# Attention output of a cross-attention + mixture-of-experts kernel: turned by VectorE in 32 x 32 blocks instead of by TensorE, and divided by GpSimd

**Trace summary.** The page is one execution under the profiler, slowest core; times in us unless marked ns, Lnnn a source line. Parts: engine busy times, 40 slices in busy tenths (PEclk is TensorE's granted clock), DMA queues, the critical chain, the costliest instruction groups (busy, mean ns, idle before and its releaser), DMA issues.

```text
span 737.8 us, 19461 instructions
## 1 busy us (share of the span) xinstructions
PE 686.1 (93%) x5967; PEld 482.5 (65%) x5967; DVE 583.4 (79%) x1535; ACT 521.9 (71%) x1211; POOL 471.0 (64%) x817
## 2 busy tenths in 40 slices
PE   2689999999999999999999999999778999999995
PEld 1456666666666656666666666665467888888784
DVE  6789999999899889989989988998347544466566
ACT  3278988989888888888898888877631355554440
POOL 3676777766877768778777787762542046565552
PEclk9999999999999999999999999999998999999997
DMA  5666544444546463444545445442282345688774
GB/s 158 183 184 199 154 132 138 132 137 145 176 141 190 137 189 125 154 144 144 167 133 155 139 154 161 125 143 91 66 280 99 106 137 168 216 257 280 228 230 145
DMA packets 97146, 118.81 MB, mean 161 GB/s; under 512 B 12820, under 2 KB 81303, under 8 KB 97048
## 3 DMA queue, kind: packets, MB, share of 16 engines
q1 hardware_dynamic: 89684, 100.16, 44.3%
q0 software_dynamic: 6864, 16.93, 6.5%
q10 hardware_dynamic: 500, 0.49, 0.3%
HBM read 76.87 MB, written 42.11 MB: 161 GB/s over the span
## 4 chain that ended last, share of the span: by engine, by line
PE 57%; DVE 14%; issue 12%; ACT 7%; DMA 4%; another core or an unknown queue 0%; SPq 0%; POOL 0%; DVEq 0%; ACTq 0%; POOLq 0%
PE bank_st L1586 9%; PE bank_o L1386 8%; PE bank_st L1462 8%; PE bank_s L1401 8%; DVE M L1167 8%; PE bank_s L1604 5%; PE bank_st L1364 4%; ACT Pr L835 4%; DMA QK<-Mt 3%; PE bank_b L1443 2%; PE bank_s L1371 2%; PE bank_b L1478 2%; PE bank_b L1574 1%; PE bank_a L1574 1%; DVE work L1223 1%
## 5 line engine op out<-in xcount | busy, mean ns | idle before, releaser
L1167 DVE TENSOR_REDUCE M<-bank_s 128x2 f32<-128x512 f32 x512 | 340.2, 681 | 40.2 <-PE bank_s L1401 36.3
L835 ACT ACTIVATE Pr<-bank_st 128x512 f32<-128x512 f32 x503 | 291.4, 595 | 28.2 <-PE bank_st L1462 22.6
L1401 PE MATMUL bank_s<-QK 72*128 72x256 bf16 x1024 | 189.5, 275 | 10.1 <-DMA QK<-parts 6.6
L1462 PE MATMUL bank_st<-QK 98*128 98x256 bf16 x1006 | 194.0, 274 | 3.9 <-DMA QK<-Mt 2.5
L1386 PE MATMUL bank_o<-Pr,wide 128*32 128x256 f32 x2048 | 137.8, 384 | 0.5 <-ACT Pr L835 0.5
L1462 PEld LDWEIGHTS bank_st<-QK 98*128 98x128 bf16 x1006 | 81.6, 97 | 75.5 <-ACT Pr L835 29.0
L771 POOL DMA_INDIRECT results<-Pr,ids_out x79 | 78.6, 995 | 81.3 <-issue 43.8
L1401 PEld LDWEIGHTS bank_s<-QK 72*128 72x128 bf16 x1024 | 95.3, 98 | 38.7 <-DVE M L1167 14.8
L739 POOL TENSOR_TENSOR work<-turned,tab 128x256 f32<-128x256 f32 x62 | 45.7, 737 | 86.2 <-ACT turned L801 84.0
L1586 PE MATMUL bank_st<-QK,xn 128*128 x316 | 82.4, 383 | 0.8 <-issue 0.6
L694 POOL DMA_INDIRECT slots<-ring,slot x64 | 64.3, 1005 | 29.0 <-issue 13.0
(11 more groups left out here) (178 smaller groups left out, 1095.3 us busy)
## 6 DMA issues: line engine op xcount, KB each, us to landing
QK<-parts SPq DMA_DIRECT2D x127, 288.0 KB
parts<-parts_sb SPq DMA_DIRECT2D x64, 192.0 KB, 2.4
wide<-slots SPq DMA_DIRECT2D x79, 130.0 KB
ctx_kv<-ctx_dram SPq DMA_DIRECT2D x64, 128.0 KB, 2.7
xT_all<-results SPq DMA_DIRECT2D x14, 512.0 KB
QK<-w_gu SPq DMA_DIRECT2D x8, 512.0 KB
parts<-parts_sb SPq DMA_DIRECT2D x31, 128.0 KB, 2.7
X<-x_dram SPq DMA_DIRECT2D x7, 512.0 KB, 5.3
```

The lines of the kernel that those rows point to most:

```text
L835: nc.scalar.activation(Pr[k][:], bank_of_scores(at.r, k)[:], ACT.Exp, scale=SCALE).then_inc(s_exp, 1)
L1167: nc.vector.tensor_reduce(M[:, c, 2 * ORDER[k]:2 * ORDER[k] + 2], bank_s[S_BANK[c][k]][:].rearrange("p (a s) -> p a s", a=2), AX.X, ALU.ma ...
L1401: last = nc.tensor.matmul(bank_s[S_BANK[at.mod(2)][k]][:, T * t:T * t + T], Q[c][0:KR, ORDER[k], P * t:P * t + P], K[c][0:KR, ORDER[k], :] ...
L1462: last = nc.tensor.matmul(bank_of_scores(at.r, k)[:, T * s:T * s + T], K[c][0:MROW + 2, ORDER[k], P * s:P * s + P], Q[c][0:MROW + 2, ORDER ...
```

**Starting point.**

| | before |
|---|---|
| median of 3 runs | 722.09 us |
| span of the profiled execution | 737.8 us |
| TensorE busy | 686.1 us (93%) |
| VectorE busy | 583.4 us (79%) |
| ScalarE busy | 521.9 us (71%) |
| GpSimd busy | 471.0 us (64%) |

**Computes.**

```python
# per batch b of 64: x[b] and c[b] are 64 channels x 256 positions; 8 heads of 8 channels
q, k, v = heads(proj(layernorm(x), Wq, bq)), heads(proj(c, Wk, bk)), heads(proj(c, Wv, bv))
q, k = rotary(q), rotary(k)                        # both 256 x 8 per head
scores = q @ k.T / sqrt(8)                         # 256 x 256 per head
out = softmax(scores, axis=-1) @ v                 # 256 x 8 per head
x = x + Wo @ out.as_64_channels_by_256 + bo
x = x + moe(layernorm(x))                          # 4096 rows, 16 experts, the best 2, and a shared expert
```

**Modification.** The product by the values stays as it was. VectorE now transposes `bank_o` straight into `O`, 32 x 32 block by block, in slot 3, and takes the reciprocals from `O` in slot 4. GpSimd multiplies `O` by them into `On`, ahead of its product by the sines for the rotary embedding. VectorE transposes `On` into `OT` by blocks, once for two batches, in slot 6 of even steps. The copies of ScalarE and the transposes of TensorE on this way are gone. Since the rows of `OT` now stand in another order (32 for each pair of heads: 16 of the one batch, 16 of the other), Wo comes from a tile `w_o` of its own, filled by one memset and eight small transfers at step 0. `prob` and `gate` of the router have tiles of their own, and waits of TensorE for `bank_a` and `bank_b` on the removed work are dropped.

```diff
+                if at.r == 0:
+                    sp.wait_ge(s_zero, 11)
+                    for q in range(4):
+                        for b in range(2):
+                            row = 32 * q + 16 * b
+                            sp.dma_start(w_o[row:row + 16, C * b:C * b + C],
+                                         w6[16 * q:16 * q + 16, 5, :]).then_inc(s_wo, 16)
...
                 if at.r == -2:
                     split_maxima(at)
+                if at.has(-1):
+                    wait(pool, s_rc, at.value(1, 0))
+                    if at.mod(2, -1) == 0:
+                        wait(pool, s_OT, at.pairs(-1))
+                    nc.gpsimd.tensor_tensor(
+                        by_batch(On)[:, :, at.mod(2, -1)], by_head(O)[:, :, :, 0:D],
+                        rden[:].rearrange("p (q g o) -> p q g o", g=2, o=1).to_broadcast([P, T // 32, 2, D]),
+                        ALU.mult).then_inc(s_On, 1)
                 if at.has(6) and at.r >= -4:
...
-                    if k == 2 and at.has(-1):
-
-                        wait(act, s_PV, at.value(2, 0))
-                        wait(act, s_T1, at.value(1, -1))
-                        nc.scalar.activation(O[:], bank_o[:, 0:T], ACT.Copy).then_inc(s_Oe, 1)
...
-                    if k == 7 and at.r % 2 == 0 and at.has(-2):
-
-                        wait(act, s_BT, at.pairs(-2, add=1))
-                        wait(act, s_WO, at.pairs(-2))
-                        nc.scalar.activation(OT[:], bank_b[:, 0:T], ACT.Copy).then_inc(s_BTe, 1)
...
-                    if k == 5 and at.has(-1):
-                        o = bank_a[:, 0:T].rearrange("p (a j e) -> p a j e", a=2, e=32)[:, :, :, 0:2 * D + 2]
-                        o = o.rearrange("p a j (g e) -> p a j g e", g=2)
-
-                        wait(dve, s_T1, at.value(1, 0))
-                        wait(dve, s_On, at.value(1, -1))
-                        nc.vector.reciprocal(rden[:].rearrange("p (a j g) -> p a j g", a=2, g=2),
-                                             o[:, :, :, :, D]).then_inc(s_rc, 1)
-                        wait(dve, s_rc, at.value(1, 0))
...
-                        nc.vector.tensor_tensor(
-                            On[at.odd_pair(-1)][:, :, C * half:C * half + C]
-                            .rearrange("p a (j g e) -> p a j g e", g=2, e=D), o[:, :, :, :, 0:D],
...
+                    if k == 3 and at.has(-1):
+
+                        wait(dve, s_PV, at.value(2, 0))
+                        wait(dve, s_On, at.value(1, -1))
+                        nc.vector.transpose(O[:], bank_o[:, 0:T]).then_inc(s_Oe, 1)
+                    if k == 4 and at.has(-1):
+                        wait(dve, s_Oe, at.value(1, 0))
+                        nc.vector.reciprocal(rden[:].rearrange("p (q g) -> p q g", g=2),
+                                             by_head(O)[:, :, :, D]).then_inc(s_rc, 1)
+                    if k == 6 and at.r % 2 == 0 and at.has(-2):
+
+                        wait(dve, s_On, at.value(1, 0))
+                        wait(dve, s_WO, at.pairs(-2))
+                        nc.vector.transpose(OT[:], On[:]).then_inc(s_OT, 1)
...
-                    if k == 4 and at.has(-1):
-
-                        wait(pe, s_Oe, at.value(1, 0))
-                        held(at, bank_a, (s_tme, at.value(1, 2), NB))
...
-                        for t in range(2):
-                            last = nc.tensor.transpose(bank_a[:, P * t:P * t + P], O[:, P * t:P * t + P], ident[:])
-                        last.then_inc(s_T1, 1)
...
-                    if even and k == 6 and at.has(-2):
-
-                        wait(pe, s_On, at.value(1, 0))
-                        held(at, bank_b, (s_rope, at.value(1, 7), NB))
...
-                        for t in range(2):
-                            last = nc.tensor.transpose(bank_b[:, P * t:P * t + P], On[at.odd_pair(-2)][:, t, :], ident[:])
-                        last.then_inc(s_BT, 1)
```

More of the change, by code:

```diff
@@ L171, in xattn_moe @@
         Vcols = [wide[:, 1024 * i:1024 * i + 1024] for i in range(2)]
+        w_o = sb("w_o", [P, P])
         O = sb("O", [P, T])
         rden = sb("rden", [P, 16])
-        On = [sb(f"On{i}", [P, 2, P]) for i in range(2)]
+        On = sb("On", [P, T])
         OT = sb("OT", [P, T])
@@ L215, in xattn_moe @@
         owner, first_row = table[:, 0], table[:, 1]
-        prob = On[0][:, 0, :].rearrange("p (k n) -> p k n", n=TT)
-        gate = On[1][:, 1, 0:2 * TT].rearrange("p (k n) -> p k n", n=TT)
+        prob = sb("prob", [P, 4, TT])[:]
+        gate = sb("gate", [P, 2, TT])[:]
         Lm, Le = Pr[4], Pr[5]
@@ L294, in xattn_moe @@
         s_Oe = sem("s_Oe")
-        s_T1 = sem("s_T1")
         s_rc = sem("s_rc")
         s_On = sem("s_On")
-        s_BT = sem("s_BT")
-        s_BTe = sem("s_BTe")
+        s_OT = sem("s_OT")
+        s_wo = sem("s_wo")
         s_WO = sem("s_WO")
@@ L353, in xattn_moe, with by_head, by_batch @@
         s_o = [sem(f"s_o{i}") for i in range(2)]
+        def by_head(t):
+            return t[:].rearrange("p (q r) -> p q r", r=32)[:, :, 0:2 * D + 2].rearrange("p q (g e) -> p q g e", g=2)
+        def by_batch(t):
+            return t[:].rearrange("p (q b g e) -> p q b g e", b=2, g=2, e=D)
         FIRST, LAST = -8, 73
@@ L640, in _ @@
             pieces += [(Qf[i][PAD:P], 0.0) for i in range(1, 4)]
+            pieces.append((w_o[:], 0.0))
             for n, (piece, fill) in enumerate(pieces):
@@ L1193, in step @@
                                                 br[:], ALU.add).then_inc(s_lge, 1)
-                    if k == 5 and at.has(-1):
-                        o = bank_a[:, 0:T].rearrange("p (a j e) -> p a j e", a=2, e=32)[:, :, :, 0:2 * D + 2]
-                        o = o.rearrange("p a j (g e) -> p a j g e", g=2)
-                        wait(dve, s_T1, at.value(1, 0))
+                    if k == 3 and at.has(-1):
+                        wait(dve, s_PV, at.value(2, 0))
                         wait(dve, s_On, at.value(1, -1))
-                        nc.vector.reciprocal(rden[:].rearrange("p (a j g) -> p a j g", a=2, g=2),
-                                             o[:, :, :, :, D]).then_inc(s_rc, 1)
-                        wait(dve, s_rc, at.value(1, 0))
-                        half = at.mod(2, -1)
-                        if half == 0:
-                            wait(dve, s_BT, at.pairs(-1, add=-1))
-                        nc.vector.tensor_tensor(
-                            On[at.odd_pair(-1)][:, :, C * half:C * half + C]
-                            .rearrange("p a (j g e) -> p a j g e", g=2, e=D), o[:, :, :, :, 0:D],
-                            rden[:].rearrange("p (a j g o) -> p a j g o", a=2, g=2, o=1)
-                            .to_broadcast([P, 2, H // 2, 2, D]),
-                            ALU.mult).then_inc(s_On, 1)
+                        nc.vector.transpose(O[:], bank_o[:, 0:T]).then_inc(s_Oe, 1)
[7 more added lines that the diff above has]
+                        nc.vector.transpose(OT[:], On[:]).then_inc(s_OT, 1)
                     if k == 5 and at.has(6):
@@ L1240, in step @@
                         dve.wait_ge(s_PV, 2 * NB)
-                        dve.wait_ge(s_BT, NP)
                         nc.vector.tensor_tensor(prob[:, 1, :], m1[:, 1, :], m1[:, 0, :], ALU.subtract)
@@ L1349, in readers @@
                 if bank is bank_a:
[L1350 to L1354, removed]
+                    return ((s_tme, at.value(1, 1), NB), (s_Ve, at.pairs(0 if even else 1, add=1), NP))
+                norm = -8 if even else -7
+                return ((s_rope, at.value(1, 6), NB), (s_x2, at.pairs(-4 if even else -5, add=1), NP),
                         (s_xte, at.pairs(norm if even else -7, add=1), NP), (s_lge, at.pairs(norm, add=1), NP))
@@ L1468, in step @@
                     if not even and k == 1 and at.has(-3):
-                        held(at, bank_b, (s_BTe, at.pairs(-3, add=1), NP))
-                        nc.tensor.matmul(bank_b[:, 0:T], w[:, 5, :], OT[:], start=True, stop=True).then_inc(s_WO, 1)
+                        if at.r == 3:
+                            pe.wait_ge(s_wo, 16 * 8)
+                        held(at, bank_b, (s_OT, at.pairs(-3, add=1), NP))
+                        nc.tensor.matmul(bank_b[:, 0:T], w_o[:], OT[:], start=True, stop=True).then_inc(s_WO, 1)
                     if even and k == (3 if at.r == DRAIN else 2) and at.has(-6):
@@ L1485, in step @@
                             wait(pe, s_rt, placed(PLACED.index((at.r - 1, 6)), 1) - 1)
-                        held(at, bank_a, (s_On, at.value(1, -1), NB) if even else (s_Ve, at.pairs(1, add=1), NP))
+                        held(at, bank_a, (s_Ve, at.pairs(0 if even else 1, add=1), NP))
                         nc.tensor.transpose(bank_a[:].bitcast(BF16)[0:4 * H, 0:P],
@@ L1491, in step @@
                         values(at, 1)
-                    if k == 4 and at.has(-1):
-                        wait(pe, s_Oe, at.value(1, 0))
```

(18 more changed lines are left out.)

**Forecast.** VectorE was to become the bound of the attention steps, at 7.6 instead of 7.7 us a step; some 0.1 us less over 60 steps gives 5 to 6 us, so 717 us, between 705 and 732.

**Outcome.** The kernel now needs 0.82% more time.

The changed kernel takes 727.99 us (median of 5, 725.97 to 728.74) against 721.24 us (median of 5, 719.11 to 723.33) for the kernel before: a ratio of 1.0082, with a 95% interval from 1.0055 to 1.0109. It is about 6 us slower: the medians differ by 6.75 us, and the ratio, which is not that of the two medians, gives 5.9.

What follows compares the result with a forecast made beforehand.

Steps and rivals of the forecast that it cites:

- Start, router and experts stay as they are.: Outside the attention steps: the prediction expected no change in time there.
- a step of 7.6 instead of 7.7 us, 5 to 6 us in all: Attention steps: VectorE becomes the bound, each step some 0.1 us shorter, giving 5 to 6 us over 60 steps.
- stop starving VectorE: Attention steps: relieved TensorE and ScalarE have room; VectorE had lost 0.6 us a step waiting for scores.
- 7.4 with its gaps: VectorE's need per attention step: from 6.96 to about 7.3 us busy, 7.4 with small gaps.
- A block transpose was put at 0.415 us: VectorE in attention steps: a transpose of 256 columns costs what a copy of 256 columns costs, 0.415 us.
- GpSimd's product was to hide: GpSimd in attention steps: product of 128 columns, under 0.74 us, hides in most steps within its idle time.
- TensorE's relief: TensorE in attention steps: two transposes and half as much again for those back removed, 0.3 to 0.4 us a step.
- VectorE's added work: VectorE in attention steps: 0.62 us of transposes added, a product of 0.29 us removed, net 0.33 us more.
- The named way to the slower side: Attention steps: score waits come from TensorE's order and do not shrink, giving 732 us; slower by over 0.3% had chance 0.30.

**Why the prediction was wrong.**

The forecast was 717 us, faster, with the kernel at 721 to 722 before; the changed kernel took 728.0 us, inside the range of 705 to 732 but on the other side. That it lies in the range is luck: it got there in a way that the forecast did not name.

**The main cause: eight small transfers ahead of urgent ones.** The block transposes need the rows of Wo in another order, and the change fills the new tile at step 0 with eight transfers of 4 KB on SyncE's queue. They take 5.03 us of that queue, so the reads of Q and K behind them leave at 44.4 instead of 39.4 us, TensorE waits 5.2 us for them (1.7 us before), and in this wait its granted clock falls to the lower level, where it stays for some 6 us (0.50 from 50 to 56 us of the execution). The first four steps last 5.85 us longer. With only these transfers moved to ScalarE's queue some 17 us earlier, the changed kernel took 722.15 us, level with before (ratio 0.9977 to 1.0021). With nothing but these transfers added, the kernel before took 727.44 us. Both ways the difference is the measured loss of 6 us.

**The step that failed: "Start, router and experts stay as they are."** The prediction listed what the change adds on VectorE and GpSimd and left SyncE's queue out, though the diff shows the eight transfers. The trace of before would have priced them: an issue of that queue mostly takes 0.36 to 0.80 us, whatever it moves (0.68 us for the 8 KB of the maxima), and at that place it had no gap of 5 us. The Trainium skill puts a sequencer's dispatch at about 50 ns and calls descriptor generation small (DMA: Bandwidth & Descriptors, "Anatomy of one DMA — SWDGE (gpsimd) path"). By that, eight would cost next to nothing; that section is about GpSimd's path, these transfers go out from SyncE, and the measured 0.63 us each is what counts here.

**The second step that failed: a step of 7.6 instead of 7.7 us, 5 to 6 us in all.** Between steps 18 and 56 a step took 7.77 us before (295.3 / 38) and 7.74 us after (294.1 / 38). The kernel before with the eight transfers added, whose trace has fewer stray long pairs, mostly shows pairs of steps of 15.34 to 15.46 us there, and the changed kernel 15.38 to 15.53. And with the transfers moved to ScalarE's queue the changed kernel shows no gain (722.15 us). The reasoning was that TensorE and ScalarE, once relieved, would stop starving VectorE, and that VectorE would then set a shorter step. The first half held: VectorE's wait for scores in the window from 300 to 400 us fell from 8.0 to 0.8 us. The second did not, for three pairs of steps in four. VectorE was busy 13.8 to 14.6 us in them, of about 15.45. With 0.26 us of this taken away in one of the three kinds (the transpose back left out, 720.0 us in all), that pair stayed as long. The fourth kind does follow VectorE: it is busy 14.87 of 15.45 us there, a product added to it lengthens the pair by 0.30 us, and with GpSimd's product left out VectorE is busy 0.19 us less and the pair 0.18 shorter. So where VectorE is the bound, it needs 7.7 us a step and not 7.4 with its gaps. For half of the later pairs, what sets them is a wait that the forecast did not name, though the kernel before has it too: SyncE's queue holds the transfer of the maxima until GpSimd has issued that step's two stores. Without this hold, in the changed kernel with the transfers moved, the time was 715.7 us, and these pairs fell from about 15.4 to 14.8 or 15.1 us. For the last quarter of the pairs the cause stays open. The exchange between TensorE's scores and ScalarE's exponentials fits: from 180 to 480 us each waits some 40 us for the other. That it sets them was only argued.

**What was right.** A block transpose was put at 0.415 us from a copy of the same size, and took 0.440 us out of PSUM and 0.435 us out of SBUF. The Trainium skill says of the transposing front end that it is "Pipelined to sustain one element per cycle per lane" (Vector Engine (DVE) Microarchitecture Reference, "3.8 The reshape front-end and per-opcode configuration"). That agrees with a cost near a copy's, though the traces hold one size only and cannot separate a rate from a fixed part. GpSimd's product was to hide: it took 0.41 us, and with it left out the changed kernel with the transfers moved took 720.0 us instead of 722.15, not clearly less. TensorE's relief was put at 0.3 to 0.4 us a step; its rows add up to 0.42 (0.28 and half as much again), and its weight loads from 300 to 400 us fell from 65.45 to 60.21 us, 0.40 a step. VectorE's added work was put at 0.33 us a step; its busy time there rose from 90.5 to 93.3 us, 0.22 a step. The named way to the slower side, that the waits for scores would not shrink, is not what happened; the kernel became slower in another way.

**Where the gain of TensorE and ScalarE went.** ScalarE lost 5.5 us of work in the window of 100 us, and TensorE 0.4 us a step by its weight loads, and no later step became clearly shorter. In the changed kernel ScalarE waits 54 us for scores between 100 and 480 us, where it waited 14 for them and 20 for the attention output before. TensorE waits more for VectorE's maxima (23 us of weight loads, where it was 8). That the copy taken from ScalarE had stood in a hole that TensorE's product by the values makes in any case would fit, and was not tested.

**What to carry to other kernels.**

Price every new transfer by what its queue takes to issue it, which hardly depends on its size, and look at what stands behind it in that queue. Constants that are needed only later belong in a gap of some queue (one larger transfer should do too, but was not tried), and not ahead of the first reads that TensorE waits for. And before work is moved off an engine that looks full, look for waits that no engine's load explains, such as a queue that holds a transfer for another engine's stores: relieving TensorE and ScalarE shortened none of the later steps here, and dropping one hold took 4.5 us out of 38 of them. Check too that leaving work out frees the engine that it is meant to free: leaving out 10.9 us of VectorE's work lowered its busy time by 2.0 us, in part since other instructions of it waited longer for GpSimd.

**What the runs showed of the hardware.**

- Eight transfers of 4 KB (16 rows of 256 bytes) took 5.03 and 4.49 us of SyncE's queue, and 4.8 us of ScalarE's, which for that time did not start its next activation: 4.10 us before it are put down to issuing.
- TensorE's clock went to the lower level around one wait in which it had nothing to do: of 5.0 us in the changed kernel (granted 0.65 and then 0.50 in two windows of 4 us), and of 4.3 us in the kernel before with the transfers added (0.84 and 0.73). Around a wait of 1.5 us at the same place in the kernel before it stayed at 1.00.
- Two VectorE instructions with both inputs in SBUF, when they started while an instruction of GpSimd was running on SBUF data, ended just behind it. With the product by the reciprocals on VectorE, it took 0.27 to 0.29 us in 41 of 64 steps and 0.67 to 0.77 in the 23 in which it started during GpSimd's product of 256 columns; once it started 0.2 us ahead of GpSimd's and took 0.27. With one input in PSUM it took 0.29 us in all 64 steps, also where it started during that product (143.57 us, GpSimd's from 143.40 to 144.14). The other, with inputs of 128x64, had a mean of 357 to 367 ns in one kernel and of 685 to 724 ns in another, where it started nearer to the start of GpSimd's. The Trainium skill tells of an "exclusive lock" on a port pair that VectorE with two SBUF inputs and a GpSimd instruction that reads SBUF share, held for the whole instruction by whichever starts first (SBUF — State Buffer, "SBUF: two separate sides"). The traces agree.
